# The first attention's batch loop as straight code, with the conditioning slices at other places of VectorE's program

### What does this kernel compute?

```python
def _bi_wkv(r, k, v, w, u, time_emb):            # called four times, k = v = fside
    tf = sigmoid(sum(time_emb, axis=-1))[:, None, None]
    decay = exp(-exp(w))[None, :] * (0.5 + 0.5 * tf[:, :, 0])
    ek = exp(minimum(k, 30.0)); ekv = ek * v
    def step(carry, x):
        a, b = carry; ekv_t, ek_t = x
        a = a * decay + ekv_t; b = b * decay + ek_t
        return (a, b), (a, b)
    _, (nf, df) = lax.scan(step, init, (ekv_t, ek_t))
    _, (nb, db) = lax.scan(step, init, (ekv_t, ek_t), reverse=True)
    euk = exp(minimum(u + k, 30.0))
    num = nf + nb - ekv + euk * v
    den = df + db - ek + euk
    return sigmoid(r) * (num / maximum(den, 1e-8)) * (0.8 + 0.2 * tf)

# the first attention, 16 heads of 16, per batch
logits = _cross_head_proj(q @ k.T, pre...)       # mixes the heads, before and after the softmax
probs  = _cross_head_proj(softmax(causal(logits)), post...)
x = x + (probs @ v) @ w_o.T
```

### Which lines change?

The loops over the batches become loops of the program text, so every wait has a constant. The backward scans read `ekv` and `ek` themselves, backward, and `stage` is gone. A slice has 12 steps now: `shifted`, two forward scans, two backward scans, `own_term`, `floor`, four reciprocals (`invert`), `finish`. In each turn one slice (`own`) begins in the prologue and goes on behind head pairs, and the other (`split`) begins in the tail and ends in the next turn's prologue; that of the last turn, slice 8, ends among the shared expert's units. ScalarE's exponential of the second slice moves from the heads to the end of the tail.

```diff
-            with st.loop(B, OWN0) as b:
+            split = []
+            for b in range(B):
...
-                def stage(src):
-                    if "scan" in done:
-                        dve.wait_ge(*done["scan"])
-                    st(dve.tensor_scalar(euv[:], src[:, :, cols], 1.0, None, ALU.mult))
-                    done["stage"] = st.last
-
-                def backward(back):
-
-                    dve.wait_ge(*done["stage"])
+                def backward(back, src):
+
                     for c in range(CT):
-                        st(dve.tensor_tensor_scan(back[:, c, T - 2::-1], euv[:, c, T - 1:0:-1], rate(c, T - 1), 0.0,
-                                                  ALU.add, ALU.mult))
+                        last = (b + 1) * T - 1
+                        st(dve.tensor_tensor_scan(back[:, c, T - 2::-1], src[:, c, last:last + 1 - T:-1], rate(c, T - 1),
+                                                  0.0, ALU.add, ALU.mult))
...
                 scaled_qk(0, 1)
+                for step in split[6:9]:
+                    step()
...
                 scaled_qk(1, 3)
+                for step in split[9:10]:
+                    step()
...
                     st.tell(dve.tensor_copy(turned(u), turned_bank(u)), evac_d, b * EVD0 + 4 + u // 2)
+                for step in split[10:12]:
+                    step()
                 dve.wait_ge(projected, b * PROJ0 + 18)
                 st.tell(dve.tensor_copy(rankq[:, 0], ps[:, 2, 0:384]), evac_d, b * EVD0 + 9)
+                own = slice_steps(2 * b + 1, 2 * b + 1)
+                for step in own[0:2]:
+                    step()
...
-                one, two = slice_steps(b * 2 + 1, b * 2 + 1), slice_steps(b * 2 + 2, b * 2 + 2)
-                extra = {0: one[0:2], 1: one[2:4], 2: one[4:6], 3: one[6:7], 4: one[7:8], 7: one[8:11], 8: one[11:],
-                         9: two[0:2], 10: two[2:4], 11: two[4:6], 12: two[6:7], 13: two[7:8], 16: two[8:11],
-                         17: two[11:]}
+                extra = {0: own[3:4], 1: own[4:5], 2: own[5:6], 4: own[6:8], 5: own[8:9], 6: own[9:10], 7: own[10:12]}
                 for n in range(2):
                     diagonals_pre(n)
+                for step in own[2:3]:
+                    step()
...
-                    for step in extra.get(2 * p, []) + extra.get(2 * p + 1, []):
+                    for step in extra.get(p, []):
                         step()
...
                     st.tell(dve.tensor_copy(mixqT[:, i], ps[:, i, 0:384]), tail_dve, b * 4 + 1 + i)
+                split = slice_steps(2 * b + 2, 2 * b + 2)
+                for step in split[0:4]:
+                    step()
                 dve.wait_ge(tail_pe, b * TAIL0 + 6)
...
                 st.tell(dve.tensor_copy(oT.rearrange("p a t -> p (a t)"), ps[:, 3]), tail_dve, b * 4 + 4)
+                for step in split[4:6]:
+                    step()
                 dve.wait_ge(tail_pe, b * TAIL0 + 9)
...
+                if u >= 6:
+                    split[u]()
```

On ScalarE, and likewise `for b in range(B)` on GpSimd and TensorE:

```diff
-                    for n in pair:
-                        if n in SLICE_EXP:
-                            exp_slice(b * 2 + 1 + SLICE_EXP.index(n))
+                    if p == 0:
+                        exp_slice(2 * b + 1)
...
                     act.activation(mixkT[:, i], ps[:, 2 + i, 0:384], ACT.Copy).then_inc(tail_act, 1)
+                exp_slice(2 * b + 2)
```

More of the change, by code:

```diff
@@ L6 @@
-from contextlib import ExitStack, contextmanager
+from contextlib import ExitStack
 import concourse.bass as bass
@@ L51 @@
 EARLY = FIRST_LATE + 1
-OWN0 = 62
 PROJ0, EVA0, EVD0, TAIL0 = 21, 13, 10, 9
-SLICE_EXP = (1, 10)
 TURNS = [(0, 0), (0, 1), (0, 4), (1, 0), (1, 1), (1, 4), (0, 2), (0, 3), (1, 2), (1, 3)]
@@ L64, in __init__ @@
     def __init__(self, eng, own):
-        self.eng, self.own, self.n, self.term = eng, own, 0, 0
+        self.eng, self.own, self.n = eng, own, 0
         self.last = None
@@ L70, in __call__ @@
         self.n += 1
-        self.last = (self.own, self.term + self.n)
+        self.last = (self.own, self.n)
     def tell(self, ins, sem, value):
@@ L79, in settle @@
         self.eng.wait_ge(*self.last)
[L81 to L89, removed]
 def spread(ap, axis, n):
@@ L467, in _ @@
             sum_slice(0)
-            with st.loop(B, 6) as b:
+            for b in range(B):
                 pool.wait_ge(norm_in, b + 1)
@@ L549, in _ @@
             sigmoid_batch(0)
-            with st.loop(B, 0) as b:
+            for b in range(B):
                 for h in range(2):
@@ L842, in slice_steps @@
             def slice_steps(n, nth, early=False):
-                i, b = divmod(n, B) if isinstance(n, int) else (
-                    nc.s_assert_within(n >> 2, 0, 3, skip_runtime_bounds_check_because="n < 16"), n & 3)
-                cols = bass.ds(b * T, T)
+                i, b = divmod(n, B)
+                cols = slice(b * T, (b + 1) * T)
                 done = {}
@@ L921, in slice_steps @@
                 return [*([] if early else [shifted]), lambda: forward(num, ekv), lambda: forward(den, ek),
-                        lambda: stage(ekv), lambda: backward(backn), lambda: stage(ek), lambda: backward(backd),
+                        lambda: backward(backn, ekv), lambda: backward(backd, ek),
                         *([early_own_term, early_sums] if early else [own_term]), floor, *(lambda q=q: invert(q) for q in range(4)), finish]
@@ L1085, in _ @@
                     st.tell(dve.tensor_copy(mixqT[:, i], ps[:, i, 0:384]), tail_dve, b * 4 + 1 + i)
+                split = slice_steps(2 * b + 2, 2 * b + 2)
+                for step in split[0:4]:
+                    step()
                 dve.wait_ge(tail_pe, b * TAIL0 + 6)
-                own = [ps[:, 4 + tt].rearrange("p (n e h) -> p e n h", e=2, h=HD0) for tt in range(TT)]
+                made = [ps[:, 4 + tt].rearrange("p (n e h) -> p e n h", e=2, h=HD0) for tt in range(TT)]
                 for tt in range(TT):
                     st(dve.scalar_tensor_tensor(heads(o_tok[:, tt]), spread(dd[:, tt, 32:48], 2, HD0), 1.0,
-                                                own[tt][:, 0], ALU.add, ALU.mult))
+                                                made[tt][:, 0], ALU.add, ALU.mult))
                 for i in range(2):
@@ L1099, in _ @@
                 for tt in range(TT):
-                    st(dve.tensor_tensor(heads(o_tok[:, tt]), heads(o_tok[:, tt]), own[tt][:, 1], ALU.add))
+                    st(dve.tensor_tensor(heads(o_tok[:, tt]), heads(o_tok[:, tt]), made[tt][:, 1], ALU.add))
                 st.settle()
@@ L1510, in _ @@
             pe.wait_ge(ld["attn0"], 128)
-            with pe.Fori(0, B) as b:
+            for b in range(B):
                 pe.wait_ge(xc_ready, b + 1)
```

### What did one profiled run look like?

How to read it: one execution, slowest core, us unless ns; L and a number is a source line. 1 busy time by engine, 2 the same in 40 slices (tenths; PEclk the granted TensorE clock), 3 DMA queues, 4 the chain that set the end, 5 groups by cost and what they waited for, 6 DMA issues and landing times.

```text
span 1267.2 us, 19030 instructions
## 1 busy us (share of the span) xinstructions
PE 1026.2 (81%) x6320; PEld 730.6 (58%) x6320; DVE 819.8 (65%) x2070; ACT 599.5 (47%) x1449; POOL 212.8 (17%) x179
## 2 busy tenths in 40 slices
PE   0788787878788688877999888878898966999995
PEld 0666665756667566665456655633333343888884
DVE  4479847894689757984529888567667541454542
ACT  3177616772378427762143333135566721454442
POOL 1001100110010100110643433300000004123222
PEclk9989798998989888987999999979999965999998
DMA  9999300000000000002348888514564607487772
GB/s 264 237 230 230 74 1 0 1 0 1 1 0 1 1 1 1 0 1 93 135 136 285 279 248 282 187 43 168 188 215 161 232 34 269 153 242 212 216 237 31
DMA packets 74879, 161.18 MB, mean 127 GB/s; under 512 B 10643, under 2 KB 56991, under 8 KB 70433
## 3 DMA queue, kind: packets, MB, share of 16 engines
q1 hardware_dynamic: 65904, 145.52, 37.9%
q0 software_dynamic: 8880, 14.60, 4.4%
HBM read 127.68 MB, written 62.62 MB: 150 GB/s over the span
## 4 chain that ended last, share of the span: by engine, by line
PE 44%; DVE 25%; DMA 13%; ACT 8%; issue 7%; POOL 2%; SPq 1%; DVEq 0%; ACTq 0%; POOLq 0%
PE ps L1507 41%; DMA out<-arena 7%; DVE arena L1041 3%; DVE arena L1017 3%; DMA made<-arena 2%; DMA arena<-in_w0all 2%; DVE arena L1340 2%; POOL out L519 1%; ACT arena L608 1%; DVE den L911 1%; DVE arena L1025 1%; DVE arena L1008 1%; DVE arena L991 1%; ACT arena L601 1%; ACT arena L593 1%
## 5 line engine op out<-in xcount | busy, mean ns | idle before, releaser
L1507 PE MATMUL ps<-arena 128*128 128x256 f16 (+15 forms) x4712 | 803.9, 348 | 92.1 <-ACT arena L601 30.0
L1507 PEld LDWEIGHTS ps<-arena 128*128 128x128 f32 (+8 forms) x4712 | 547.7, 154 | 274.9 <-issue 103.7
L1491 DVE CAST arena<-arena 128x256 f16<-128x256 f32 x120 | 36.6, 305 | 109.8 <-ACT arena L794 109.8
L1041 DVE SCALAR_TENSOR_TENSOR arena<-arena 128x128 f32<-128x128 f32 x240 | 91.8, 445 | 3.0 <-ACT arena L593 3.0
L1340 DVE TENSOR_REDUCE arena<-ps 128x4 f16<-128x1024 f32 (+1 forms) x48 | 58.9, 1228 | 50.0 <-PE ps L1507 50.0
L794 ACT ACTIVATE arena<-ps,arena 128x256 f32<-128x256 f32 x120 | 55.9, 475 | 58.1 <-PE ps L1507 58.0
L608 ACT ACTIVATE arena<-ident,arena 128x128 f32<-128x128 f32 x256 | 80.8, 386 | 0.0
L519 POOL DMA_INDIRECT out<-arena x30 | 47.6, 1586 | 144.6 <-DMA out<-arena 77.7
L460 POOL TENSOR_TENSOR den<-den,backd 128x512 f32<-128x512 f32 x9 | 11.4, 1271 | 355.6 <-DVE euv L899 355.6
L489 POOL DMA_INDIRECT made<-arena x47 | 52.6, 1120 | 104.0 <-DVE arena L1253 104.0
L1008 DVE SCALAR_TENSOR_TENSOR arena<-arena,ps 128x128 f32<-128x128 f32 (+1 forms) x128 | 46.7, 407 | 35.6 <-PE ps L1507 32.9
(11 more groups left out here) (282 smaller groups left out, 1298.0 us busy)
## 6 DMA issues: line engine op xcount, KB each, us to landing
arena<-split SPq DMA_DIRECT2D x15, 2048.0 KB, 9.2
arena<-in_w0all SPq DMA_DIRECT2D x47, 608.0 KB, 4.7
slots<-in_blank SPq DMA_DIRECT2D x17, 1040.0 KB, 16.8
arena<-in_w1all SPq DMA_DIRECT2D x16, 1024.0 KB, 6.5
split<-arena SPq DMA_DIRECT2D x32, 512.0 KB, 3.9
slots<-in_blank SPq DMA_DIRECT2D x9, 1072.0 KB, 19.5
arena<-slots SPq DMA_DIRECT2D x47, 130.0 KB, 3.5
arena<-slots SPq DMA_DIRECT2D x15, 268.0 KB, 2.9
```

What stands on the lines that cost most here:

```text
L1041: ins = dve.scalar_tensor_tensor(dst, prob[:, n % 3, tiles[tt]], w, dst, ALU.mult, ALU.add)
L1507: return pe.matmul(o, l, r, start=start, stop=stop, skip_group_check=shared)
```

### How fast was the old version?

| what | value |
|---|---|
| median of 3 runs | 1276.93 us (1274.65 to 1281.18) |
| the profiled execution's own time | 1268.98 us |
| its span | 1267.2 us |
| busy: TensorE (PE) | 1026.2 us, 81% |
| busy: VectorE (DVE) | 819.8 us, 65% |
| busy: ScalarE (ACT) | 599.5 us, 47% |
| busy: GpSimd (POOL) | 212.8 us, 17% |
| chain that ended last | PE 44%, DVE 25%, DMA 13%, ACT 8%, issue 7% |

### What was predicted before the run?

VectorE was taken to set the pace in the head pairs that carry most slice work. Heads -30, moved steps +2, constant waits and missing copies -4 gave -32 us: 1245 us predicted, between 1230 and 1262.

### Did it help?

The kernel now needs 2.4% less time.

The kernel with the change takes 1249.53 us (median of 4 runs, 1247.38 to 1251.99), the kernel before it on the same chip 1278.59 us (4 runs, 1274.65 to 1281.18): a ratio of 0.9762, 95% interval 0.9734 to 0.9791, or about 29 us less. The profiled execution took 1248.21 us of its own, beside a span of 1246.3 us.

A forecast was written before the change was run, and what follows sets the result against it.

The forecast's parts named there:

- last stretch: End of a turn's heads, 12.60 us: losing GpSimd's sums beside VectorE's mixes and maxima was to save 2.5 us.
- forecast at -7.5 us a turn: First attention's head pairs and last stretch: slice work and sums moved away save 7.5 us a turn, 30 in four.
- the pair that took 11.49 us before: Head pair paced by VectorE's slice work: should fall to 8.78 us, saving 2.7 us.
- that of 9.93: Head pair paced by VectorE's slice work: should fall to 8.78 us, saving 1.1 us.
- that of 11.05: Head pair that keeps GpSimd's sums, beside which VectorE's operations run longer: should give about 1.2 us.
- The first two pairs: Start of a turn's heads: the pair with low clock while the pipeline fills was to stay as it is.
- Straight code should cost nothing: Written-out batch loops: no cost expected, since the first turn, whose instructions are new, lasts as long as the others.
- 4 us for constant waits and for the seven late slices: Constant waits and seven late slices without copies (0.85 us each) may give 4 us together; tiles there mostly wait for DMA.
- charged 2 us in four turns: Moved steps just fit tail waits of 4.21 and 3.53 us and prologue waits; charged 0.5 us a turn.
- The way to a slower kernel: Nearly all 13 us of moved steps exposed: a turn loses 5.5 us net, kernel about 1299 us; slower given 0.03.

### Why was the prediction right in direction and size, and which steps were not?

**The main cause.** The kernel became faster, 1278.59 to 1249.53 us, mainly because the conditioning slices' steps went to other places. The heads lost 37.1 us in four turns, in two ways. In the pairs where VectorE set the pace, steps moved out into waits that it had elsewhere; three such pairs fell from 32.47 to 28.29 us in turn 1. And GpSimd's four sums, which follow a slice's own term, no longer run beside the last pair; with the matmuls that end the heads, that last stretch fell from 75.7 to 56.0 us in four turns, about half of the whole.

With the slices put back to their old places, and all else of the change kept, the first attention took 538.4 us instead of 517.1; the kernel before took 550.3. So 21.3 of its 33.2 us are the places: the three pairs took 30.64 us there, 2.35 more a turn, and the last stretch 71.4 us in four turns, 15.4 more, while the prologues took 3.9 less. Writing the loops out, done alone on the kernel before, gave 6.3 us, and scans without copies the remaining 5.6, of which 3.4 are two prologues that were longer in the run with copies (32.7 us against 31.0). In whole runs the three kernels stand at ratios of 0.994 (straight code), 0.9883 (and no copies) and 0.9762 (and the new places) to the kernel before.

**The heads, forecast at -7.5 us a turn, gave -9.3.** Pair by pair in turn 1 the forecast was close: the pair that took 11.49 us before was to lose 2.7 and lost 2.1, that of 9.93 was to lose 1.1 and lost 1.15, that of 11.05, which keeps GpSimd's sums, was to lose 1.2 and lost 0.9. The first two pairs, in the second of which the pipeline fills at a low clock (granted 0.71 before, 0.75 after), were to stay as they are and took 19.9 us together instead of 20.2. Of the last stretch the forecast took VectorE's part alone, 12.60 us less 2.5, and that came exactly (10.11).

**The term that was mis-sized is the last stretch.** Behind VectorE's part stand 20 matmuls that end the heads, which the sum left out. They fell from 6.49 to 3.63 us, so the stretch up to the tail lost 5.4 us in turn 1 (18.93 to 13.58), not 2.5. The sums' part in it was tested: when the change was kept and its slice ran later, so that GpSimd's four sums fell beside the last pair again, the granted clock of that stretch fell from 1.00 to 0.81, the matmuls took 6.28 us and the stretch 18.07. Ahead of the fall VectorE's two maxima took 1.07 and 1.48 us instead of 0.28 and 0.42, and TensorE stood idle for 1.84 us where it had gone on without a gap. The durations of the matmuls, 6.28 and 3.63 us, differ by a factor of 1.7, and the clock's two levels (2.4 and 1.2 GHz) by 2. In the kernel before the granted clock was already 0.83 in VectorE's part of that stretch, and the forecast did not follow it to the matmuls behind. The sums are not the only way there: in turn 2 of the kernel with the change the matmuls took 5.32 us with no sums beside them. Over the seven kernels, of four turns each, they were slow in all 16 turns with sums beside the last pair (5.3 to 6.5 us) and in 4 of 12 without.

The slowing itself agrees with a rule of the Trainium skill, "SBUF — State Buffer", section "Who interferes with whom": a VectorE instruction with two SBUF inputs contends with a GpSimd instruction that reads SBUF. The trace agrees for the mixes, which have two such inputs: four took 3.41 us beside sums and 1.40 us apart from them.

**"Straight code should cost nothing" held for the heads and not for every prologue.** Written out alone, the loops took 9.2 us from the heads of the kernel before and put 3.2 on its prologues. In the pair of 11.49 us they saved 0.78 us while VectorE's busy time stayed at 10.60: the idle 0.27 and 0.40 us between slice steps went, where VectorE's sequencer had worked out values from the loop's counter. The forecast had counted 4 us for constant waits and for the seven late slices, apart from the heads. That gain and the copies' lie largely in the head pairs, which the -7.5 a turn had already priced as slices gone altogether, so they do not come on top of it. The stretch of the late slices' tiles gave 1.8 us.

The Trainium skill, "Runtime: NRT & Kernel Launch", section "Instruction fetch mechanics", gives as one reason why run-time control flow is expensive that a taken branch forces a fetch when its target is not in the two pages of instructions at hand. No run here shows such a stall: the stretch over the branch, from one turn's residual add to the next turn's first ranks, took 31.2 to 31.3 us with the loops and 31.0 us in the kernel without loops and copies that kept the old places.

**The tail and the prologue, charged 2 us in four turns, took 3.9.** The tails took 0.1 us more in all, so the scans fit as forecast: behind them VectorE still waited 0.19 us for TensorE, and 1.67 us ahead of the residual add. The way to a slower kernel, most of the 13 us of moved steps exposed, did not come about. The loss is one prologue of four, that of turn 2, 35.2 us instead of 31.3: its 32 rank matmuls took 8.43 us instead of 5.48 in turn 1, and the granted clock over the prologue was 0.87 where turn 1's had 0.95. With TensorE's loop in hardware it was the prologue of another turn, so it is not tied to steps of a certain slice. Why one prologue is hit stays open.

**What was not foreseen is a loss behind the attention.** The shared expert's work is done in twelve units, and the last two of them were released late, 3.6 and 9.3 us behind the end of TensorE's last record of them. By the program only TensorE's count could hold them: the product of VectorE that they also wait for had ended at 605.0 us, and ScalarE began at 614.3. The stretch from the attention to the experts' tiles took 90.7 us instead of 76.7, so that of 34.5 us won up to there 20.9 remained at the end, between the two profiled executions. The medians lie 29.1 us apart; the profiled execution of the kernel before was quicker than all its other runs. A second profile of it had 82.3 us in that stretch, with one unit 4 us late. Three explanations do not hold by themselves: without any slice step among the units the stretch took 90.4 us, with TensorE's loop in hardware 92.5, with all slices at their old places 90.5. That the loops written out on the other engines make the units later is possible, since with loops written out and nothing else changed the stretch took 85.3 us; one profile of each kernel does not settle it. The cause stays open.

The forecast of 1245 us was near partly by luck, because two errors went against each other: 7.1 us too little for the heads, and nothing for the late units, which cost 14.0 us against the first profile of the kernel before and 8.4 against the second.

### What carries over to other kernels?

Where one engine sets the pace in some stages and waits in others, independent work belongs in its waits; read the slack stage by stage, not from the share of busy time. Price a stretch up to the last instruction of the next engine: a delay on one engine can be followed by a lower clock on TensorE, and the matmuls behind it can then cost more than the delay (2.65 us behind a wait of 1.84 here). What runs beside the pace-setter and slows it should stand where TensorE has enough work, not at the end of a stage.

### What did the runs show of the hardware?

- Four GpSimd additions of 1.3 us each cost 1.25 us beside a full pair and 4.5 us beside the last pair, where TensorE had little else to do; the granted clock was 1.00 in the first case and 0.81 in the second. Without sums there, the 20 matmuls that end the heads still took 5.3 to 6.4 us instead of 3.63 in 4 of 12 turns.
- With batch loops of the hardware, slice steps that followed one another had 0.27 to 0.40 us of idleness between them that the written-out program did not have; writing the loops out alone was worth 0.6% of the kernel (ratio 0.994, 0.9914 to 0.9965).
- ScalarE's release after the last matmuls of a stage came 3.6 and 9.3 us behind the end of TensorE's records, with no recorded releaser, in the last two units of the kernel with the change. One or both were late in every kernel with loops written out and in one of two profiles of the kernel before. The last two intervals between units were 10.60 and 5.66 us with the change; 5.48 and 12.60, 6.95 and 10.52, 6.42 and 9.16, 3.58 and 10.13, and 3.92 and 11.19 in the five other kernels; and 3.58 and 3.44, or 3.57 and 7.43, in the kernel before.
